# Attention on one core: rings of three PSUM banks, the shifted pass in two row tiles, and a padded copy of the queries for the maximum pass

## The chip, the cores and the metric

The kernel runs on one core of one Trainium2 chip. Its time is device microseconds of one execution. Three runs before the change gave 1063.51, 1061.12 and 1061.0 us, a median of 1061.12 us. One more execution was recorded by the hardware profiler: 1060.7 us, of which 1058.9 us lie between its first and its last instruction.

Five engines work in parallel, each on an instruction stream of its own, and wait for one another on semaphores: TensorE (PE; its weight loads are shown apart, as PEld), VectorE (DVE), ScalarE (ACT), GpSimd (POOL) and SyncE (SP), which only issues transfers. Matrix products land in PSUM, 8 banks of 128 x 512 fp32.

## The reference

The input x is 8 sequences of 512 tokens of 128 numbers. Three residual steps follow one another:

```python
x = x + 0.5 * ffn(layernorm(x))     # 8 experts, top 2, hidden 512
x = x + attention(layernorm(x))     # 16 heads of 8 numbers
x = x + 0.5 * ffn(layernorm(x))     # the same weights again

def attention(x):                   # all biases left out here
    q, k, v = x @ Wq.T, x @ Wk.T, x @ Wv.T      # 16 heads x 8
    scores = einsum('bqhd,bkhd->bhqk', q, k) * 8 ** -0.5
    return einsum('bhqk,bkhd->bqhd', softmax(scores), v) @ Wo.T
```

The change touches the attention step alone.

## The kernel before

**Phases.** PE, DVE, ACT, POOL and SP each run a first FFN phase (routing, 71 tiles of 128 tokens through their experts), then `attention()`, then the second FFN phase. Attention takes the sequences b = 0..7 one after the other. `sequences` writes out b = 0, loops over b = 1..4 and writes out 5, 6 and 7.

**Groups and steps.** The 16 heads of a sequence are four groups g of four heads j (`G`, `J`). A group is four steps c = 0..3 (`BT`); a step works on 128 keys of the group. So there are 128 steps, and the order of work within a step is written out by hand, for each engine on its own.

**Two passes over the scores.** Queries and keys are split into a high and a low fp32r part, and a head's 8 numbers stand on 32 rows as (high, low) x (high, low), so that one product of 128 x 512 gives the whole score. The *maximum pass* (`scores`, L883) puts 128 queries against all 512 keys of a head into one PSUM bank, and DVE takes the row's maximum (`maximum`, L1220). It runs two groups ahead. The *shifted pass* (`shifted`, L893) puts 128 keys against all 512 queries; two more rows of `qx` hold the negated maximum as high and low part, and two rows of ones in `kx` add it. All 128 rows are multiplied; those past the 34 used ones are zero. ACT turns two banks at a time into exponentials (`exps`, L690, 128 x 1024), and `values` (L905) multiplies them by v: four heads in four column tiles of 32.

**Banks.** `ps_st` is two places of two banks each for the shifted pass, `ps_s` is two banks for the maximum pass, `ps_acc` and `ps_spare` are one each. At the start of attention the maximum pass uses the first four banks (`ps_first`).

**PE's order in a step:** shifted (heads 0 and 1), scores, shifted (heads 2 and 3), scores, values of the step before, scores, one small task in `ps_spare`, scores. `SPARE` says which task: `turn_max` in (g, 0), the q and k projections of the next sequence in (0, 2) and (0, 3), and so on. The last two groups of the last sequence have no scores.

**From the maximum to the shifted pass.** `turn_max` (L867) turns a group's 16 columns of maxima with four transposes; ACT copies them as high part (`max_high_part`, L684), DVE subtracts for the low part (`max_done`, L1226); SP stores both to DRAM (`max_rows`, L565), waits until they are there, and reads them back into two rows of `qx` (L567). The first shifted product of a group waits for `max_in[g]`.

**How queries and keys get there.** For each sequence SP stores q and k (`store_qk`, L540) to DRAM. For each group `expand_qk` issues two transfers of q into `qx` (L549), each with two copies of 8 rows made by a stride of zero in front; two of k into `kx` (L552); and one from `qx` to `qx` (L554) that writes zeros over the maximum rows, as the maximum pass reads them too. It waits until the shifted pass that read the buffer last is through, and until k is stored. `store_qk` waits for all expansions of the sequence before. SP's order for sequence b is: expand (b, 3), max (b, 1), store q and k of b + 1, expand (b + 1, 0), max (b, 2), expand (b + 1, 1), max (b, 3), expand (b + 1, 2), max (b + 1, 0). Before the first step it is: store q, store k, expand (0, 0), (0, 1), (0, 2), max (0, 0).

**POOL** gathers the rows of later sequences (L423) meanwhile, adds, norms, and spreads v (`expand_v`).

## Time and profile before

| what | value |
|---|---|
| median of three runs | 1061.12 us (1061.0 to 1063.51) |
| profiled execution: time, span | 1060.7 us, 1058.9 us |
| granted TensorE clock, mean over the span | 0.892 |
| first to last product of the attention passes | 283.7 to 789.8 us |
| PE, DVE, ACT, POOL busy, share of the span | 82%, 66%, 53%, 40% |
| maximum pass L883 on PE | 512 products of 128 x 512 |
| shifted pass L893 on PE | 512 products of 128 x 512 |
| values L905 on PE | 1024 recorded products of 32 x 512 |

Times are us from the first instruction unless marked ns. A product's recorded time reaches past the start of the next, so the pace is read from one start to the next. A timeline row is a start, a length, the engine, the line, the operation, what it writes and reads, and how many followed one another; in brackets is the idle time before it and what ended it.

### The profile page before, as it was taken

The numbers are of one execution on the slowest core, as the hardware profiler recorded it, in microseconds if no ns is written. First come the engines' busy times: TensorE is split into PE (matmuls) and PEld (weight loads), VectorE is DVE, ScalarE is ACT, GpSimd is POOL, SyncE is SP. The second block draws the span as 40 slices with busy tenths as digits, with TensorE's granted clock in tenths as the row PEclk, the third lists the DMA queues.
The fourth block names the chain that finished last, engine by engine and source line by source line (L and its number), as shares of the span: only waits on it lengthen the run. The fifth ranks groups of instructions, "written<-read, shape, count | busy, mean of one in ns | idle before, by whom it ended". The sixth has DMA issues, their size and how long they took to land.

```text
span 1058.9 us, 20535 instructions
## 1 busy us (share of the span) xinstructions
PE 870.6 (82%) x5234; PEld 574.1 (54%) x5235; DVE 701.8 (66%) x1857; ACT 562.1 (53%) x1006; POOL 424.8 (40%) x476
## 2 busy tenths in 40 slices
PE   4447999981388998989899899999997479999980
PEld 1117999980144554545455455545533178887870
DVE  8885555540376887868788787878847954444446
ACT  2165666650025675656566565656673755555540
POOL 5575444427720421505133150200010767777770
PEclk9657999995669999989999999999997579999995
DMA  9101222210412221212213122121002011111118
GB/s 323 30 2 48 65 64 62 65 50 28 120 37 76 54 78 45 84 43 63 73 43 85 44 68 64 44 74 33 23 2 80 1 43 51 51 52 50 52 53 241
DMA packets 54621, 67.83 MB, mean 64 GB/s; under 512 B 8544, under 2 KB 42592, under 8 KB 52400
## 3 DMA queue, kind: packets, MB, share of 16 engines
q1 hardware_dynamic: 45712, 49.13, 15.8%
q0 software_dynamic: 8864, 18.17, 5.9%
q8 instruction: 20, 0.33, 0.1%
q14 instruction: 25, 0.20, 0.1%
HBM read 42.23 MB, written 24.51 MB: 63 GB/s over the span
## 4 chain that ended last, share of the span: by engine, by line
PE 52%; POOL 13%; DVE 11%; DMA 10%; issue 7%; ACT 4%; SPq 2%; DVEq 0%; POOLq 0%; ACTq 0%
PE psum L883 10%; PE psum L905 9%; PE psum L893 9%; PE psum L819 7%; PE psum L830 7%; POOL y_rows L517 6%; POOL xs L511 6%; DMA max_rows<-max_parts 5%; DVE neg_max L1220 3%; DVE xn L1067 2%; ACT tile_row L743 2%; PE psum L843 1%; DVE x L1181 1%; DMA qk_rows<-k_parts 1%; PE psum L867 1%
## 5 line engine op out<-in xcount | busy, mean ns | idle before, releaser
L1220 DVE TENSOR_REDUCE neg_max<-psum 128x1 f32<-128x512 f32 x512 | 337.5, 685 | 102.3 <-PE psum L883 101.4
L690 ACT ACTIVATE xn<-psum 128x1024 f32<-128x1024 f32 x256 | 250.9, 1022 | 140.5 <-PE psum L893 132.4
L883 PE MATMUL psum<-kx,qx 128*128 128x512 f32 x512 | 235.0, 475 | 4.5 <-DVE neg_max L1220 1.2
L893 PE MATMUL psum<-qx,kx 128*128 128x512 f32 x512 | 168.1, 413 | 21.6 <-DMA qx<-max_rows 20.0
L883 PEld LDWEIGHTS psum<-kx,qx 128*128 128x128 f32 x512 | 100.3, 198 | 143.3 <-DVE neg_max L1220 114.3
L511 POOL DMA_INDIRECT xs<-xn_rows,token x142 | 135.9, 957 | 99.7 <-PE psum L810 71.1
L819 PE MATMUL psum<-xsT,w_up 128*128 128x128 f32 x1136 | 158.8, 284 | 3.0
L830 PE MATMUL psum<-w_all,hT 128*128 x1136 | 158.7, 283 | 0.9 <-issue 0.3
L819 PEld LDWEIGHTS psum<-xsT,w_up 128*128 128x128 f32 x1136 | 141.1, 195 | 13.5 <-issue 8.7
L1164 DVE TENSOR_SCALAR hT<-psum,w_up 128x128 f32<-128x128 f32 x284 | 86.5, 347 | 93.2 <-PE psum L819 93.2
L658 ACT ACTIVATE hT<-psum,w_up 128x128 f32<-128x128 f32 x284 | 88.7, 363 | 107.0 <-PE psum L819 107.0
L830 PEld LDWEIGHTS psum<-w_all,hT 128*128 128x128 f32 x1136 | 138.7, 193 | 9.4 <-issue 5.1
L905 PE MATMUL psum<-xn,vx 128*32 128x512 f32 x1024 | 138.7, 614 | 0.4 <-ACT xn L690 0.4
L409 POOL COPY vx<-v_rows 128x128 f32<-128x128 f32 x32 | 9.0, 291 | 288.7 <-DVE v_rows L1212 261.1
L893 PEld LDWEIGHTS psum<-qx,kx 128*128 128x128 f32 x512 | 99.2, 198 | 45.7 <-issue 16.5
L649 ACT ACTIVATE w_up<-w_all 128x644 f32 x142 | 104.9, 740 | 28.5 <-issue 19.1
L1172 DVE TENSOR_TENSOR ys<-psum,w_up 128x128 f32<-128x128 f32 x142 | 41.5, 292 | 57.3 <-PE psum L830 57.3
L517 POOL DMA_INDIRECT y_rows<-ys,row_of x71 | 70.0, 986 | 22.2 <-issue 20.4
L423 POOL DMA_INDIRECT rows<-y_slots,slot_now x64 | 61.3, 958 | 23.4 <-issue 17.1
L500 POOL TENSOR_SCALAR in_lane<-lane,slot_lane 128x128 bf16<-128x128 bf16 x64 | 40.7, 653 | 41.9 <-DVE slot_tile L1116 22.5
L810 PE MATMUL psum<-ident,xs 128*128 128x128 f32 x142 | 42.5, 300 | 17.2 <-DMA xs<-xn_rows,token 9.6
L1155 DVE COPY xsT<-psum 128x128 f32<-128x128 f32 x142 | 40.6, 286 | 17.8 <-PE psum L810 13.6
(133 smaller groups left out, 751.7 us busy)
## 6 DMA issues: line engine op xcount, KB each, us to landing
qx<-qk_rows SPq DMA_DIRECT2D x64, 128.0 KB
kx<-qk_rows SPq DMA_DIRECT2D x64, 128.0 KB
w_all<-in_experts SPq DMA_DIRECT2D x8, 578.0 KB, 8.6
y_slots<-ys SPq DMA_DIRECT2D x71, 64.0 KB, 1.5
xn_rows<-xn SPq DMA_DIRECT2D x16, 256.0 KB, 2.6
qk_rows<-q_parts SPq DMA_DIRECT2D x8, 512.0 KB, 2.8
qk_rows<-k_parts SPq DMA_DIRECT2D x8, 512.0 KB, 2.8
xn<-y_rows SPq DMA_DIRECT2D x16, 256.0 KB, 4.4
```

The costliest lines, as they stand in the source:

```text
L511: nc.gpsimd.indirect_dma_start(xs[:, t % AHEAD, :], None, xn_rows, bass.IndirectOffsetOnAxis(ap=token[:, t:t + 1], axis=0)).then_inc(xs_in ...
L517: nc.gpsimd.indirect_dma_start(y_rows, bass.IndirectOffsetOnAxis(ap=row_of[:, m:m + 1], axis=0), ys[:, m % AHEAD, :], None).then_inc(y_out ...
L649: nc.scalar.activation(w_up[:, k % AHEAD, :], w_all[:, one(e), 0:W2_AT], ACT.Copy).then_inc(w_up_sb, 1)
L658: last = nc.scalar.activation(hT[:, b, c, :], ps_h[b][c], ACT.Relu, bias=w_up[:, k % AHEAD, B1_AT + c:B1_AT + c + 1])
L690: nc.scalar.activation(probs[:, c % 2, 2 * half:2 * half + 2, :], ps_st[half], ACT.Exp, scale=HD ** -0.5).then_inc(exp_sb, 1)
L819: mm = nc.tensor.matmul(ps_h[b][c], w_up[:, k % AHEAD, c * P:(c + 1) * P], xsT[:, b, :], start=True, stop=True)
L830: mm = nc.tensor.matmul(ps_y[b], hT[:, b, c, :], w_all[:, one(e), W2_AT + c * D:W2_AT + (c + 1) * D].rearrange("p e n -> p (e n)"), start= ...
L883: nc.tensor.matmul(banks[c % len(banks)], qx[:, g, j, c * P:(c + 1) * P], kx[:, g, j, :], start=True, stop=True).then_inc(s_ps, 1)
L893: mm = nc.tensor.matmul(ps_st[half][:, i, :], kx[:, g, j, c * P:(c + 1) * P], qx[:, g, j, :], start=True, stop=True)
L905: mm = nc.tensor.matmul(ps_acc[32 * j:32 * j + 32, :], vx[:, c, J * g + j, :], probs[:, c % 2, j, :], start=(c == 0), stop=(c == BT - 1))
L1164: last = nc.vector.tensor_scalar(hT[:, b, c, :], ps_h[b][c], w_up[:, k % AHEAD, B1_AT + c:B1_AT + c + 1], 0.0, ALU.add, ALU.max)
L1220: nc.vector.tensor_reduce(neg_max[:, g % 2, j, c:c + 1], banks[c % len(banks)], AX.X, ALU.max, negate=True).then_inc(s_max, 1)
```

## The change

- **Shifted pass in row tiles.** `kx` and `qx` now hold two heads above one another: heads 0 and 1 of a group on rows 0 to 33, heads 2 and 3 on rows 64 to 97. `shifted(b, g, c, t)` issues two products on 34 rows each, one on either half, into two banks.
- **Maximum pass on all rows.** It multiplies all 128 rows of `kx` with `qp`, a new copy of the queries that is zero on the half that a head doesn't use. `qp` has no maximum rows, so that the copy from `qx` to `qx` is dropped.
- **Rings of three.** Both passes have three banks in turn (`ring`). Exponentials are four instructions of 128 x 512 a step in place of two of 128 x 1024. The first two groups use six banks.
- **The maximum's way.** DVE splits the maxima before they are turned (`split_high`, `split_low`, each on 128 x 16), PE turns them with one transpose, ACT copies 32 x 128 (`max_out`), and SP writes them straight into `qx` in two transfers. `max_rows` and its wait are gone.
- **Expansions.** `expand_qk` issues twelve transfers in place of five: for each half and each (high, low) one of k, one of q into `qp` and one of q into `qx`.
- **PE's order in a step:** scores, shifted, scores, values of the step before, scores, shifted, scores, small task.
- **Constants.** POOL clears `qp` only; DVE fills `kx` with ones.

```diff
+TILE = 64
+ROW_TILES = P // TILE
+PAIRS = J // ROW_TILES
+ALL = SHIFT + 2
+RING = 3
...
-        qx = sb("qx", [P, G, J, S], F32R)
-        kx = sb("kx", [P, G, J, S], F32R)
+        qp = sb("qp", [P, G, J, S], F32R)
+        qx = sb("qx", [P, G, PAIRS, S], F32R)
+        kx = sb("kx", [P, G, PAIRS, S], F32R)
...
+        def ring(n):
+
+            places = [k % RING for k in range(J * BT * G - 1)] + [1]
+            back = 1
+            while places[n - back] != places[n]:
+                back += 1
+            return places[n], back
...
-                q_of, k_of = (qk_rows[i].rearrange("h (d g j) n -> g h d (j n)", d=HD, g=G)[g] for i in range(2))
-                for h in range(2):
-                    sp.dma_start(qx[2 * HD * h:2 * HD * (h + 1), g, :, :].rearrange("p j n -> p (j n)").bitcast(F32),
-                                 q_of[h].unsqueeze(0).to_broadcast([2, HD, J * S])).then_inc(qkx_in[g], 16)
-                for r in range(2):
-                    sp.dma_start(kx[2 * HD * r:2 * HD * (r + 1), g, :, :].rearrange("p j n -> p (j n)").bitcast(F32),
-                                 k_of).then_inc(qkx_in[g], 16)
-                sp.dma_start(qx[SHIFT:SHIFT + 2, g, :, :].rearrange("p j n -> p (j n)").bitcast(F32),
-                             qx[SHIFT + 2:SHIFT + 4, g, :, :].rearrange("p j n -> p (j n)").bitcast(F32)).then_inc(qkx_in[g], 16)
+                q_of, k_of = (qk_rows[w].rearrange("h (d g i t) n -> g i h d (t n)", d=HD, g=G, i=ROW_TILES)[g] for w in range(2))
+                for i in range(ROW_TILES):
+                    for h in range(2):
+                        at = slice(TILE * i + 2 * HD * h, TILE * i + 2 * HD * h + 2 * HD)
+                        q_wide = q_of[i, h].unsqueeze(0).to_broadcast([2, HD, PAIRS * S])
+                        sp.dma_start(kx[at, g, :, :].rearrange("p t n -> p (t n)").bitcast(F32), k_of[i]).then_inc(qkx_in[g], 16)
+                        sp.dma_start(qp[at, g, PAIRS * i:PAIRS * i + PAIRS, :].rearrange("p t n -> p (t n)").bitcast(F32),
+                                     q_wide).then_inc(qkx_in[g], 16)
+                        sp.dma_start(qx[at, g, :, :].rearrange("p t n -> p (t n)").bitcast(F32), q_wide).then_inc(qkx_in[g], 16)
...
-                sp.dma_start(max_rows.rearrange("h j n -> j h n"), max_parts[:].bitcast(F32)).then_inc(max_stored, 16)
-                wait_alone(sp, max_stored, 16 * (u + 1))
-                sp.dma_start(qx[SHIFT:SHIFT + 2, g, :, :].rearrange("p j n -> p (j n)").bitcast(F32),
-                             max_rows.rearrange("h j n -> h (j n)")).then_inc(max_in[g], 16)
+                for i in range(ROW_TILES):
+                    at = TILE * i + SHIFT
+                    sp.dma_start(qx[at:at + 2, g, :, :].rearrange("p t (c n) -> p (t c) n", c=BT).bitcast(F32),
+                                 max_parts[lines * i:lines * (i + 1), g % 2, :].bitcast(F32)).then_inc(max_in[g], 16)
...
+            def shifted(b, g, c, t):
+
+                if c == 0 and t == 0:
+                    pe.wait_ge(max_in[g], MAX_IN * (b + 1))
+                first = 16 * g + 4 * c + ROW_TILES * t
+                last_use = max(first + i - ring(first + i)[1] for i in range(ROW_TILES))
+                wait(pe, exp_sb, 64 * b + last_use + 1)
+                for i in range(ROW_TILES):
+                    rows_of = slice(TILE * i, TILE * i + ALL)
+                    nc.tensor.matmul(ps_st[ring(first + i)[0]], kx[rows_of, g, t, c * P:(c + 1) * P], qx[rows_of, g, t, :],
+                                     start=True, stop=True).then_inc(st_ps, 1)
...
                             for i in range(BT):
-                                if i < 2:
-                                    shifted(b, g, c, i)
-                                if i == 2 and c:
-                                    values(b, g, c - 1)
-                                elif i == 2 and not (first and g == 0):
-                                    values(b - (g == 0), (g - 1) % G, BT - 1)
-                                if i == 3:
-                                    spare_task(b, g, c, first, after)
                                 if ahead:
                                     scores(b + (g + 2) // G, (g + 2) % G, c, i)
+                                if i % 2 == 0:
+                                    shifted(b, g, c, i // 2)
+                                if i == 1 and c:
+                                    values(b, g, c - 1)
+                                elif i == 1 and not (first and g == 0):
+                                    values(b - (g == 0), (g - 1) % G, BT - 1)
+                            spare_task(b, g, c, first, after)
```

## Rows read from the trace of the kernel before

**Rows 1.** The chain that ended last, in order of time: start, length, what.

```profile
385.95 2.81 DMA qk_rows<-k_parts
392.29 6.90 DMA max_rows<-max_parts
399.27 1.89 DMA qx<-max_rows
401.29 1.22 PE psum L893 x2
```

**Rows 2.** The shifted pass by its line: what ended PE's idle time (us, times).

```profile
  DMA qx<-max_rows: 29.9, 10
```

**Rows 3.** PE's timeline, one step of group 1.

```profile
387.49 0.62 PE L893 MATMUL psum<-qx,kx 128*128 128x512 f32 x2
387.96 0.40 PE L883 MATMUL psum<-kx,qx 128*128 128x512 f32 x1
...
388.65 0.39 PE L883 MATMUL psum<-kx,qx 128*128 128x512 f32 x1
388.97 1.07 PE L905 MATMUL psum<-xn,vx 128*32 128x512 f32 x8
389.97 0.50 PE L883 MATMUL psum<-kx,qx 128*128 128x512 f32 x1
...
390.97 0.62 PE L893 MATMUL psum<-qx,kx 128*128 128x512 f32 x2
```

**Rows 4.** PE's timeline, the two values that stand around a wait between groups.

```profile
395.93 1.07 PE L905 MATMUL psum<-xn,vx 128*32 128x512 f32 x8
...
404.14 1.09 PE L905 MATMUL psum<-xn,vx 128*32 128x512 f32 x8
```

**Rows 5.** SP's timeline: the transfers issued for one group.

```profile
389.00 1.30 SPq L549 DMA_DIRECT2D qx<-qk_rows  x2
390.35 1.01 SPq L552 DMA_DIRECT2D kx<-qk_rows  x2
391.40 0.60 SPq L554 DMA_DIRECT2D qx<-qx  x1
```

**Rows 6.** Stretches: length, busy time of PE, PEld, DVE, ACT, POOL; clock, DMA share, GB/s.

```profile
401.29:463.07 61.78, 58.77 (x316) 32.05 (x317) 49.42 (x89) 38.53 (x44) 17.83 (x21) 0.97 0.23 63
...
393.00:398.00 5.00, 5.00 (x36) 3.02 (x29) 3.80 (x8) 2.50 (x3) 0.00 (x0) 1.00 0.13 49
```

**Rows 7.** Transfers by what they write and read: count and size of one.

```profile
qx<-qk_rows SPq DMA_DIRECT2D x64, 128.0 KB
...
qx<-qx SPq DMA_DIRECT2D x32, 16.0 KB
```

**Rows 8.** PE's timeline in the last group, whose steps have no scores.

```profile
776.85 1.30 PE L893 MATMUL psum<-qx,kx 128*128 128x512 f32 x4
778.09 1.07 PE L905 MATMUL psum<-xn,vx 128*32 128x512 f32 x8
779.08 1.27 PE L893 MATMUL psum<-qx,kx 128*128 128x512 f32 x4
```

**Rows 9.** Groups of instructions: count, busy us, mean ns of one, idle before.

```profile
L690 ACT ACTIVATE xn<-psum 128x1024 f32<-128x1024 f32 x256 | 250.9, 1022 | 140.5 <-PE psum L893 132.4 <-issue 4.7
...
L893 PEld LDWEIGHTS psum<-qx,kx 128*128 128x128 f32 x512 | 99.2, 198 | 45.7 <-issue 16.5 <-DMA qx<-max_rows 9.9 <-ACT xn L690 3.9
...
L697 ACT ACTIVATE acc_sb<-psum 128x512 f32<-128x512 f32 x32 | 19.1, 598 | 10.7 <-PE psum L905 10.3
```

**Rows 10.** SP's timeline at the start of attention.

```profile
269.94 1.44 SPq L549 DMA_DIRECT2D qx<-qk_rows  x2
...
296.40 0.26 SPq L565 DMA_DIRECT2D max_rows<-max_parts  x1
```

**Rows 11.** PE's timeline at the start of attention: first scores, first shifted product.

```profile
283.69 8.63 PE L883 MATMUL psum<-kx,qx 128*128 128x512 f32 x16 [1.00 <-DMA qx<-qx]
...
305.92 1.22 PE L893 MATMUL psum<-qx,kx 128*128 128x512 f32 x2 [1.60 <-DVE neg_max L1220]
```

More of the change, by code:

```diff
@@ L224, in build @@
         max_sb = sem("max_sb")
+        max_low = sem("max_low")
         st_ps = sem("st_ps")
@@ L720, in run @@
                                 turn_attn_out(b - 1)
-                            exps(b, g, c, 0)
-                            exps(b, g, c, 1)
-                            if c == 0 and not (first and g == 0):
-                                acc_done(b - (g == 0), (g - 1) % G)
+                            for j in range(J):
+                                exps(b, g, c, j)
+                                if j == 1 and c == 0 and not (first and g == 0):
+                                    acc_done(b - (g == 0), (g - 1) % G)
                 sequences(act, run)
@@ L875, in turn_acc, with scores @@
                 mm.then_inc(acc_turned, 1)
-            def scores(b, g, j, c, banks=ps_s):
+            def scores(b, g, j, c, first_at=None):
                 if j == 0 and c == 0:
@@ L881, in scores @@
                 block = 16 * (4 * b + g) + 4 * j + c
-                wait(pe, s_max, block - len(banks) + 1)
-                nc.tensor.matmul(banks[c % len(banks)], qx[:, g, j, c * P:(c + 1) * P], kx[:, g, j, :],
-                                 start=True, stop=True).then_inc(s_ps, 1)
-            def shifted(b, g, c, half):
-                if c == 0 and half == 0:
-                    pe.wait_ge(max_in[g], 16 * (b + 1))
-                wait(pe, exp_sb, 2 * (16 * b + 4 * g + c) + half - 1)
-                for i in range(2):
-                    j = 2 * half + i
-                    mm = nc.tensor.matmul(ps_st[half][:, i, :], kx[:, g, j, c * P:(c + 1) * P], qx[:, g, j, :],
-                                          start=True, stop=True)
-                mm.then_inc(st_ps, 1)
+                if first_at is None:
+                    place, back = ring(16 * g + 4 * j + c)
+                    bank = ps_s[place]
+                else:
+                    bank, back = ps_first[first_at % len(ps_first)], len(ps_first)
+                wait(pe, s_max, block - back + 1)
+                nc.tensor.matmul(bank, qp[:, g, j, c * P:(c + 1) * P], kx[:, g, j % PAIRS, :],
+                                 start=True, stop=True).then_inc(s_ps, 1)
+            def shifted(b, g, c, t):
[8 more added lines that the diff above has]
+                                     start=True, stop=True).then_inc(st_ps, 1)
             def values(b, g, c):
                 u = 4 * b + g
-                pe.wait_ge(exp_sb, 2 * (4 * u + c) + 2)
+                pe.wait_ge(exp_sb, 4 * (4 * u + c) + 4)
                 if c == 0:
@@ L1283, in run @@
                         ahead = not (after == 0 and g >= 2)
+                        splits = tasks(g, 0, first, after) == "turn_max"
+                        if splits:
+                            split_high(b + (g + 1) // G, (g + 1) % G)
                         for c in range(BT):
@@ L1287, in run @@
                                 finish(b, at // 4, tasks(at // 4, at % 4, first, after))
+                            if splits and c == 0 and not ahead:
+                                split_low(b + (g + 1) // G, (g + 1) % G)
                             for i in range(BT):
@@ L1290, in run @@
                                     maximum(b + (g + 2) // G, (g + 2) % G, c, i)
+                                if splits and ahead and c == 0 and i == 0:
+                                    split_low(b + (g + 1) // G, (g + 1) % G)
                             if after == 0 and g == G - 1 and c < CHUNKS - 1:
```

103 lines of the change are left out of this document (51 added, 52 removed).

## The prediction

> **What bounds the kernel now.** I read the chain that ended last first, then the waits of the shifted pass, PE's timeline of one step, SP's timeline of one group, and the moved bytes by stretch. The reader is to see two things.
>
> Inside a group PE is the bound. In a stretch of one sequence, 61.78 us for 16 steps, PE is busy 58.77 us, DVE 49.42 and ACT 38.53 [rows 6]. One step takes 390.97 - 387.49 = 3.48 us [rows 3], and its pieces start one right after another. Two shifted products take 0.47 us from start to start, so 0.23 each, and so does a score. At the edges of the values it is slower: 0.32 from the score before to the values, 1.00 for the values.
>
> Between groups 1 and 2 of each sequence PE waits for the maxima. The chain shows why [rows 1]: k is stored at 385.95, landed 2.81 later; the store of the maxima issued at 392.29 lands only 6.90 later, although it is 16 KB; the read back takes 1.89; the first shifted product starts at 401.29. From k's store to that product are 15.34 us. The values on either side stand 8.21 us apart [rows 4] where a step takes 3.48. Over the kernel PE idles 29.9 us for it [rows 2].
>
> What makes the 16 KB late is the expansion ahead of it. SP issues two transfers of q, two of k and the copy from `qx` to `qx` from 389.00 on [rows 5]. From 393 to 398 the DMA share is 0.13, that is two of 16 engines, moving 49 GB/s [rows 6]. Five us at 49 GB/s are 245 KB, nearly the two q transfers of 128 KB (262,144 bytes) [rows 7]. These are the ones with two copies by a stride of zero in front. So q goes through two engines alone, and what is issued behind waits there. The Trainium skill, DMA: Bandwidth & Descriptors, section on why a DMA increments its semaphore by 16, has the rule: the engine count divides the slowest dimension, and the lowest-numbered engines are taken, so that a leading broadcast of two copies is confined to two. By that rule, the trace agrees.
>
> **Part 1, the expansions (the largest term).** Before, q moves 2 x 128 KB a group [rows 7]: 262 / 49 = 5.35 us on the two engines. After, four pairs of `qp` and `qx` make eight transfers with the same two copies in front, 16 rows of half the length, 64 KB each: 524 KB, 10.7 us. The dropped copy of 16 KB saves 0.3. So what is behind an expansion lands 5.0 us later. Issuing costs 0.65 us for a q and 0.5 for a k [rows 5], 7.2 us for twelve; that lies under the 10.7 us of data. The k transfers take the two engines as long as before: half the rows' length, twice the count.
>
> **Part 2, the maximum's way.** One trip in place of two: the read back and its issue, 401.29 - 399.27 = 2.0 us [rows 1], are gone. The two new transfers have two rows as destination, so they go behind q on the same engines.
>
> At the boundary, k's store to first shifted product becomes 15.34 - 2.0 + 5.0 = 18.3 us, +3.0. Seven sequences store a next k: **+21 us**. Nothing in PE's step shortens this, as it counts from k's store, in the last step of group 0; the four steps of group 1 lie under it. In the other groups the expansion is issued about 1 us ahead of the group, and the maxima, landing before at 10.2 us after its issue (389.00 to 399.2) [rows 1, 5], land at about 10.2 + 5.0 = 15.2: 14.2 us after the group starts, against four steps of 3.48 plus up to 0.4 for a projection, 13.9 to 14.3. Just hidden, at no cover left. The gathers of rows by POOL share the engines and make one of the four later still, that of group 3, issued in group 0; its wait lies again under that of k's store. Cost 0.
>
> **Part 3, the start.** Three expansions stand ahead of the first maxima; the first is issued at 269.94, the maxima at 296.40, with the queue clear [rows 10]. The first scores start at 283.69 on landing of the first expansion, the first shifted product at 305.92 after DVE's 32 maxima [rows 11]. The first landing moves by 5.0, and all behind it: lower bound +5.0. The third moves by 15, from 296.4 at the latest to 311.4, and two more us give 313.2: upper bound +7.3. I take **+6 us**. The lost clearing of half of `kx` on POOL and the refilled rest lie in the first FFN phase, under POOL's waits; with no cover that would be a gain of some us.
>
> **Part 4, PE's step.** No product on row tiles is in the trace; the nearest rows are the column tiles of the values. Bounds of what a pair costs: if the two run at once with no loss, 0.23 us in place of 0.47, so -0.24 a pair, -0.47 a step, 3.0 us. If they don't and each island between full products costs what the values' does, it is dearer. Where steps have no scores, four shifted products and the values' turn take 779.08 - 776.85 = 2.23 us [rows 8]; four at 0.23 and the values' 1.00 are 1.92; so a round trip into another tile form costs about 0.3 us; in the full step it is 0.09 ahead of the values [rows 3], 0.2 if as much lies behind. The new order makes two more islands a step: +0.4 to +0.6, less 0.47: -0.07 to +0.13. I take +0.07, as the pair's second weight load and the wait for banks (below) can only add. Dearest is a pair whose second weight load, 0.2 us [rows 9], is exposed as well: two a step, 0.4 more, 3.9 us. The Trainium skill, TensorEngine Tiling (Array Packing), Key Properties, says that changing the tiling mode drains TensorE: the rule speaks against alternating the modes six times a step; its section on the theoretical speedup gives up to 2x for two row tiles, which would be the step of 3.0.
>
> Steps that lie under no transfer: groups 0, 2 and 3 of seven sequences, 84, and eight of the last: 92 x 0.07 = **+6 us**.
>
> **Part 5, the rest of the step.** ACT: 598 ns for 128 x 512 against 1022 for 128 x 1024 [rows 9]; four against two add at most 4 x 0.598 - 2 x 1.022 = 0.35 us, with 38.53 of 61.78 busy [rows 6] room enough. A ring of three lets only one exponential be open while a pair is made: the pair of the next step needs the third one of this step. From that pair's start to the next are a score, a task and a score, some 1.0 us; weights, product and 0.6 us of exponential are 1.2. That wait, 0 to 0.25 us a step, is why I go above the middle. DVE: the subtraction and the wait for ACT fall away, two small ones come; it stays near 49 of 61.78, a floor of 3.0 us a step. Three banks in place of two save nothing where PE has no idle time. The last group gains no more: its 2.23 us is near ACT's 4 x 0.55.
>
> **Sum** against the profiled execution's own 1060.7 us (0.4 under the median of the runs): 21 + 6 + 6 = 33, so 1094 us.
>
> **Rivals.**
>
> *Pairs overlap, switches are free.* Step 3.0. For: 34 of 128 rows each. Against: the edges of the values. Group 2 gains 4 x 0.47 = 1.9 us seven times, eight steps of the last sequence 3.8. Groups 0 and 3 gain nothing: the transfers land 14.2 us after they start, and q's store waits for all expansions. 1060.7 + 27 - 17 = 1071 us. That is the mark of this case: steps of 3.0 and a kernel no faster.
>
> *The step grows to 3.9.* Loads one after another, exposed at each change, and the ring's wait. 92 x 0.42 = 39: 1060.7 + 27 + 39 = 1127 us.
>
> *Faster: q is spread over all engines.* If the new transfers of q, whose rows are half as long and in a tensor laid out otherwise, no longer crowd on two engines, the landing is set by SP's issuing: 3.05 + 7.2 + 2.0 = 12.3 us from k's store in place of 15.34: -21 us over seven, 1040 us, and with a step of 3.0 for all 128 steps down to about 985. It decides from where the second half of q costs less than the 2.0 us of the saved trip. Against: the zero stride stands in front as before.
>
> *No change.* The step falls by just what the transfers take; needs a gain of 27 us in 92 steps, 0.3 each, with no floor at 14.2 us.
>
> **Chances.** Forecast 0.45 (its own range 1081 to 1105: step -0.07 to +0.2), step 3.0 0.20, step 3.9 0.17, faster 0.13, no change 0.05. Slower by over 0.3%, about what a measurement can tell from no change, is the sum of the first three: 0.82; within 0.3% 0.05; faster 0.13. The range takes the first three, 1066 to 1127.
>
> **What would show it.** Right: a stretch of about 10 us at a DMA share of 0.13 and 49 GB/s behind each expansion; shifted products waiting for the two new transfers in seven places, some 18 us after k's store; first shifted product near 312; steps in groups 2 of 3.5 us, with gaps of 0.1 us at each change of tile form. Wrong: q data that ends within 3 us of its last issue (then far faster); steps of 3.0 or 3.9 in PE's timeline; waits for `max_in` in all groups, which the step's floor of 14.2 us would make; a clock lower than now in the attention stretch, as the row tiles fill less of the array, which no row here can tell.

## The result, and the profile after

The changed kernel takes 1158.85 us, median of four runs (1144.58 to 1171.04), beside 1062.13 us for the kernel before on the same chip (median of four, 1061.0 to 1063.51). The ratio is 1.082, 95% interval 1.0739 to 1.0901: slower, as forecast, but the median is 32 us beyond the upper end of the range. The ratio, here and below, compares fast runs alone; of the kernel after these are 1144.58 and 1154.02, as the other two (1163.67 and 1171.04, at a lower mean clock) count as slow. The profiled execution took 1154.02 us, 93.3 more than the one before (1060.7), with a mean granted clock of 0.836 in place of 0.892.

The page of the kernel after first: busy time by engine, the clock in 40 slices, and the two lines of the passes (busy us, mean ns of one, idle time before them and its releaser).

```profile
PE 951.4 (83%) x5138; PEld 542.9 (47%) x5139; DVE 690.3 (60%) x1889; ACT 572.4 (50%) x1262; POOL 414.7 (36%) x474
...
PEclk9659999955558989989898568698995759999995
...
L898 PE MATMUL psum<-kx,qp 128*128 128x512 f32 x512 | 277.6, 566 | 35.3 <-DMA qx<-qk_rows 34.8
...
L910 PE MATMUL psum<-qx,kx 34*128 34x512 f32 x512 | 144.6, 561 | 6.1 <-ACT xn L702 5.1
```

PE idles 34.8 us for the expansion, about what it idled for the maxima before [rows 2], so the waits alone can't be the 93 us. PE is busy for 83% of a span that is longer. Its products are slower, and the clock row says where: fives in the middle of attention, where one would look for nines.

**Where the 93.3 us are.** Up to the first turn of x, the kernel after is 10.2 us *ahead* (249.14 against 259.30). From there to the first shifted product it takes 52.0 us in place of 46.6, +5.4. From that product to the end of the passes it takes 581.3 us in place of 483.9, +97.4. The rest is +0.7.

**The boundary between groups 1 and 2.** SP's timeline of the kernel after, from the store of k on:

```profile
400.55 0.38 SPq L555 DMA_DIRECT2D qk_rows<-k_parts  x1
403.58 0.33 SPq L567 DMA_DIRECT2D kx<-qk_rows  x1
...
409.88 0.59 SPq L570 DMA_DIRECT2D qx<-qk_rows  x1
410.65 1.32 SPq L578 DMA_DIRECT2D qx<-max_parts  x2
```

And PE's timeline of the kernel after beside it: one full step, the wait, and the values behind it.

```profile
404.17 0.49 PE L898 MATMUL psum<-kx,qp 128*128 128x512 f32 x1
404.60 0.50 PE L910 MATMUL psum<-qx,kx 34*128 34x512 f32 x2
405.03 0.51 PE L898 MATMUL psum<-kx,qp 128*128 128x512 f32 x1
...
407.00 1.07 PE L921 MATMUL psum<-xn,vx 128*32 128x512 f32 x8
407.99 0.49 PE L898 MATMUL psum<-kx,qp 128*128 128x512 f32 x1
...
418.67 0.79 PE L898 MATMUL psum<-kx,qp 128*128 128x512 f32 x1 [4.61 <-DMA qx<-qk_rows]
...
420.83 1.94 PE L921 MATMUL psum<-xn,vx 128*32 128x512 f32 x8
```

Issuing twelve expansions takes 6.9 us (403.58 to 410.47); the data take longer. From 410.00 to 412.87, with all twelve issued and the next ones not yet begun, the DMA share is 0.14 at 53 GB/s, near the 0.13 and 49 of the prediction; before and behind that, bursts lie on top of it. The score at 418.67 is ahead of the shifted product in the new order, and it is what ends the wait, 18.12 us after k's store (16.9 to 19.0 at the six boundaries with a wait); the shifted product, for which the prediction had 18.3, starts at 419.38, 18.83 us after it.

The step at full clock is 407.99 - 404.17 = 3.82 us, not 3.48 [rows 3] and not the predicted 3.55. The two products of a pair do run at once: score, pair and next score start 0.43 apart. But 0.43 is what every product behind a change of form takes to the next start, where two full ones stand 0.23 apart. A pair costs 0.43 instead of the 0.47 of two shifted products, and the score behind it 0.43 instead of 0.23.

PEld's timelines show what the 0.2 us are. The first line is of the kernel after, at a change of form, the second of the kernel before, between two full products.

```profile
404.60 0.18 PEld L910 LDWEIGHTS psum<-qx,kx 34*128 34x128 f32 x2 [0.24 <-issue]
387.77 0.19 PEld L883 LDWEIGHTS psum<-kx,qx 128*128 128x128 f32 x1
```

In one form the load at 387.77 is over when its product starts at 387.96 [rows 3]; it lies under the product before. At a change of form the load starts at 404.60 together with the record of its product. So a weight load of 0.18 to 0.19 us lies open there, nearly the whole of the 0.20, as far as the modelled ends of products let one tell. Both loads of a pair fit into one such 0.18.

**The clock.** Windows of the kernel after (length, busy time of PE, PEld, DVE, ACT, POOL, clock, DMA share, GB/s), behind the wait that ended near 626, and at the end of the passes:

```profile
630.00:640.00 10.00, 10.00 (x28) 4.11 (x28) 5.12 (x10) 3.98 (x8) 0.00 (x0) 0.50 0.09 36
...
670.00:680.00 10.00, 9.89 (x27) 4.02 (x27) 5.00 (x9) 4.34 (x8) 0.10 (x1) 0.50 0.04 8
680.00:690.00 10.00, 10.00 (x47) 3.53 (x46) 6.32 (x11) 5.65 (x12) 4.80 (x5) 0.86 0.21 65
...
866.00:883.00 17.00, 13.96 (x54) 3.53 (x50) 2.92 (x19) 8.62 (x16) 1.64 (x1) 0.50 0.00 1
```

PE's timeline of the same stretch, one step of the kernel after at half clock:

```profile
634.11 1.94 PE L921 MATMUL psum<-xn,vx 128*32 128x512 f32 x8
...
640.88 1.94 PE L921 MATMUL psum<-xn,vx 128*32 128x512 f32 x8
```

PE had waited 3.80 us before this stretch, and then ran almost without a gap, yet the granted clock stays at half, 1.2 GHz, until 683, 57 us long. A step takes 6.77 us there. The first sequence starts with 54 us of it (301 to 355), and behind the wait of 3.41 us that ends at 715 it lasts until 737. The other four boundary waits, which are longer (4.22 to 5.47 us), are followed by 5 to 11 us at half clock. In the kernel before the clock is back 3 to 7 us after a wait of 2.6 to 3.6. From 864 on, in the last group, whose steps have no scores, the clock falls although no wait of PE in that group before it reached 1 us.

SP's timeline of the kernel after separates the two causes, as the stores of k mark the sequences.

```profile
540.48 0.38 SPq L555 DMA_DIRECT2D qk_rows<-k_parts  x1
...
608.51 0.38 SPq L555 DMA_DIRECT2D qk_rows<-k_parts  x1
...
698.01 0.38 SPq L555 DMA_DIRECT2D qk_rows<-k_parts  x1
```

A sequence whose clock recovers takes 68.03 us, against about 61.8 before; the one that contains the stretch from 626 to 683 takes 89.5. Seven times 68.03 - 61.8 are 44 us. The remaining 54 of the 97.4 are left to the half clock, less some 3 us of slower steps in the last sequence: where steps have no scores, PE waits 0.56 to 0.78 us a step for an exponential of ACT, and a step takes 2.67 us (858.69 to 861.36) in place of 2.23 [rows 8].

**The first phase.** DVE's and POOL's timelines of the kernel before, at the norming of the input:

```profile
17.01 2.13 DVE L1067 TENSOR_SCALAR xn<-x,meanvar,rstd 128x128 f32<-128x128 f32 x8
...
21.49 20.27 DVE L1067 TENSOR_SCALAR xn<-x,meanvar,rstd 128x128 f32<-128x128 f32 x16
...
23.27 6.97 POOL L399 MEMSET qx<- 128x8192 f32 x1
30.30 3.54 POOL L400 MEMSET kx<- 128x4096 f32 x1
33.90 6.95 POOL L402 MEMSET kx<- 2x8192 f32 x1
```

and of the kernel after:

```profile
21.50 10.78 DVE L1083 TENSOR_SCALAR xn<-x,meanvar,rstd 128x128 f32<-128x128 f32 x16
...
23.29 7.06 POOL L417 MEMSET qp<- 128x8192 f32 x1
```

The same sixteen operations of DVE take 20.27 us beside three clearings on POOL and 10.78 beside one, and PE waits for the norming. Two clearings less are 10.5 us of POOL and 9.5 us of DVE.

### The profile page after: what moved, and what is told of

Its sections match the earlier page's. It is cut to its first block, busy times and chain, and to the rows that moved or that the text cites. A ratio compares the mean times of both kernels' runs of the same rounds, so it can differ in the third digit from the quotient of the medians.

```text
span 1152.3 us, 20809 instructions
## 1 busy us (share of the span) xinstructions
PE 951.4 (83%) x5138; PEld 542.9 (47%) x5139; DVE 690.3 (60%) x1889; ACT 572.4 (50%) x1262; POOL 414.7 (36%) x474
## 4 chain that ended last, share of the span: by engine, by line
PE 56%; POOL 12%; DMA 9%; issue 7%; DVE 6%; SPq 5%; ACT 4%; DVEq 0%; ACTq 0%; POOLq 0%
PE psum L898 15%; PE psum L921 11%; PE psum L910 9%; PE psum L830 7%; PE psum L841 6%; DMA qx<-qk_rows 6%; POOL y_rows L532 6%; POOL xs L526 5%; SPq L568 2%; DMA qk_rows<-k_parts 2%; ACT tile_row L754 2%; SPq L570 2%; PE psum L854 2%; SPq L567 1%; DVE x L1197 1%
## 5 line engine op out<-in xcount | busy, mean ns | idle before, releaser
L702 ACT ACTIVATE xn<-psum 128x512 f32<-128x512 f32 x512 | 277.8, 595 | 250.0 <-PE psum L910 248.1
L898 PE MATMUL psum<-kx,qp 128*128 128x512 f32 x512 | 277.6, 566 | 35.3 <-DMA qx<-qk_rows 34.8
L898 PEld LDWEIGHTS psum<-kx,qp 128*128 128x128 f32 x512 | 108.6, 216 | 239.9 <-issue 137.1
L921 PE MATMUL psum<-xn,vx 128*32 128x512 f32 x1024 | 162.5, 712 | 1.2 <-ACT xn L702 1.2
L910 PE MATMUL psum<-qx,kx 34*128 34x512 f32 x512 | 144.6, 561 | 6.1 <-ACT xn L702 5.1
L830 PEld LDWEIGHTS psum<-xsT,w_up 128*128 128x128 f32 x1136 | 140.9, 195 | 13.2 <-issue 7.8
L910 PEld LDWEIGHTS psum<-qx,kx 34*128 34x128 f32 x512 | 53.5, 205 | 95.5 <-issue 57.3
```

The lines of the kernel that those rows point to most:

```text
L702: nc.scalar.activation(probs[:, c % 2, j, :], ps_st[place], ACT.Exp, scale=HD ** -0.5).then_inc(exp_sb, 1)
L830: mm = nc.tensor.matmul(ps_h[b][c], w_up[:, k % AHEAD, c * P:(c + 1) * P], xsT[:, b, :], start=True, stop=True)
L898: nc.tensor.matmul(bank, qp[:, g, j, c * P:(c + 1) * P], kx[:, g, j % PAIRS, :], start=True, stop=True).then_inc(s_ps, 1)
L910: nc.tensor.matmul(ps_st[ring(first + i)[0]], kx[rows_of, g, t, c * P:(c + 1) * P], qx[rows_of, g, t, :], start=True, stop=True).then_inc( ...
L921: mm = nc.tensor.matmul(ps_acc[32 * j:32 * j + 32, :], vx[:, c, J * g + j, :], probs[:, c % 2, ROW_TILES * (j % PAIRS) + j // PAIRS, :], s ...
```

## The experiments

Times are medians, with the lowest and highest run; each call had the kernel before on its own chip (1058.87, 1057.95 and 1061.82 us in the three calls).

### Are two engines the price of the expansion? Copies innermost

a_spread, the kernel after with the broadcast copies of q inside the rows, not in front, and k's rows in the same order. It computes the same; in b_spread the same edit stands in the kernel before, at L549 and L552.

```diff
-q_wide = q_of[i, h].unsqueeze(0).to_broadcast([2, HD, PAIRS * S])
+q_wide = q_of[i, h].unsqueeze(1).to_broadcast([HD, 2, PAIRS * S])
-... k_of[i]).then_inc(qkx_in[g], 16)
+... k_of[i].rearrange("h d m -> d h m")).then_inc(qkx_in[g], 16)
```

> The changed kernel with one edit: the two copies of q (and the two parts of k) stand innermost in place of outermost, so that each transfer's slowest dimension is 8 in place of 2 and the rows of a group lie in another order; the result is the same. Theory A (the transfers on two engines make the long wait between groups, and the wait makes the clock fall): the wait after k's store falls from 18.1 us to about 12, the half clock goes with it, and of the 93 us lost about 26 (transfers) and 45 (clock) come back: 1075 to 1090 us. Rival B (the row tiles alone keep the clock low, whatever the waits): only the transfers come back, 1120 to 1130 us. Rival C (the engine count is not set by the order of the dimensions): no change, 1145 to 1165 us.

> The kernel before with the same edit: copies innermost, k's rows in the same order. Theory A: the wait of 2.7 us between groups 1 and 2 and the 1.4 us that the half clock costs behind it disappear in each of seven sequences, and nothing else moves: 1062 - 29 = 1033 us. Rival C: no change, 1062 us.

a_spread took 1063.3 us in two runs and 1087 in two, at mean clocks of about 0.90 and 0.88, so no ratio is given. Theory A had 1075 to 1090; the rivals' 1120 and more are excluded. b_spread took 1025.92 us (1025.26 to 1026.2), ratio 0.969, 0.9661 to 0.9719, 7 us below what was expected. SP's timeline of b_spread:

```profile
443.74 0.30 SPq L565 DMA_DIRECT2D max_rows<-max_parts  x1
447.07 0.26 SPq L567 DMA_DIRECT2D qx<-max_rows  x1
```

The read back is issued 3.3 us after the store of the maxima, where the store alone took 6.90 to land [rows 1]: the store no longer lands late. No wait between groups is left, and a sequence takes 57.45 us. So the two engines cost the kernel before 33 us, and the kernel after 91 (1154.02 less 1063.29, the profiled executions) or some 70 against a_spread's longer runs, with the half clock behind the waits counted in. In a_spread the longest wait for an expansion is 1.2 us and a sequence takes 62.05 us, 61.1 of it 16 steps of 3.82.

### The row tiles undone

a_full, the kernel after with the shifted product on all 128 rows, from `qp`, into which the maxima are written; two copies inside `qp` keep the rows of the other heads' maxima clear. `qx` is still loaded, so the amount that is expanded stays.

```diff
-kx[rows_of, g, t, c * P:(c + 1) * P], qx[rows_of, g, t, :],
+kx[:, g, t, c * P:(c + 1) * P], qp[:, g, j, :],
```

> The changed kernel with the row tiles undone: the shifted pass multiplies all 128 rows, with the padded queries, into whose rows the maxima are now written; the queries of the row tiles are still loaded, though no longer read, so that the transfers are the same, plus two of 16 KB that clear the maximum rows. Rings, order and the maximum's way stay. Theory A (switching between tile forms costs 0.2 us each and makes the step 3.8 in place of 3.5 us; the row tiles also keep the clock from recovering after a wait): the step falls to 3.5 us or a little less, the clock recovers within 4 us of a wait, 1154 - 31 - 45 = 1078 us, up to 1090. Rival B (the long waits alone keep the clock low): the step falls, the half clock stays, 1115 to 1125 us. Rival C (the small exponentials or the ring of three are what is slow): 1145 us or more.

1094.21 us (1092.43 to 1098.05), ratio 1.0345, 1.0307 to 1.0384. PE's timeline of a_full:

```profile
404.83 0.79 PE L902 MATMUL psum<-kx,qp 128*128 128x512 f32 x1 [6.23 <-DMA qp<-qp]
...
407.03 1.94 PE L925 MATMUL psum<-xn,vx 128*32 128x512 f32 x8
...
411.70 1.06 PE L925 MATMUL psum<-xn,vx 128*32 128x512 f32 x8
...
415.19 1.06 PE L925 MATMUL psum<-xn,vx 128*32 128x512 f32 x8
```

The wait is longer than in the kernel after, 6.23 us, but the clock is back 5 us later: the second group of values takes 1.06 again, and the step behind it 3.49. So it is at each of its seven boundaries (5 to 6 us). Theory A, a lower clock through row tiles, gains, and the row tiles cost 61 us (1154.02 less 1093.18, the profiled executions) beside transfers that are the same but for the two small copies. The time is 4 us above what was expected; second waits of 1.1 to 1.6 us at the start of group 0 had not been counted.

### The amount alone, in the kernel before

b_load, the kernel before with each transfer of q issued a second time, into rows 64 to 95 of `qx`, which don't matter.

```diff
+sp.dma_start(qx[64 + 2 * HD * h:64 + 2 * HD * (h + 1), g, :, :]...,
+             q_of[h].unsqueeze(0).to_broadcast([2, HD, J * S])).then_inc(qkx_in[g], 16)
```

> The kernel before with each transfer of q issued a second time, into rows 64 to 95 of the queries, which meet zeros of the keys: the result is the same, and the two engines carry 524 KB of q a group in place of 262. Nothing else changes. Theory A (transfer term as predicted, +5.3 us a boundary, as the second trip of the maxima is kept, and about 5 at the start; the clock recovers as before, as there are no row tiles): 1062 + 7 x 5.3 + 5 = 1104 us, up to 1112. Rival B (a longer wait alone makes the clock stay at half): 1130 us or more. Rival D (the doubled load is hidden): 1062 us.

1136.55 us (1134.99 to 1137.0), ratio 1.0731, 1.0698 to 1.0764. PE's timeline of b_load:

```profile
386.49 0.74 PE L895 MATMUL psum<-qx,kx 128*128 128x512 f32 x2 [2.91 <-DMA qx<-max_rows]
...
415.05 1.06 PE L907 MATMUL psum<-xn,vx 128*32 128x512 f32 x8
425.42 1.22 PE L895 MATMUL psum<-qx,kx 128*128 128x512 f32 x2 [7.74 <-DMA qx<-max_rows]
428.27 1.32 PE L907 MATMUL psum<-xn,vx 128*32 128x512 f32 x8
```

At the boundary the price was right: values 13.2 us apart in place of 8.2 [rows 4], +5.0, and 20.57 us from k's store to the product. But at 386.49, the start of group 0, a second wait stands that was to be "just hidden". It and the steps at half clock behind it make a sequence 72.05 us, +10.3 where +5 was expected. The time is beyond theory A's 1112 and where rival B had it, but it did not come by B's mechanism, a clock that sticks: behind waits of up to 8.46 us it is back within 3 to 6 us, and steps run at 3.48 again.

### More rows in the row tiles

a_rows64, the kernel after with 64 rows in each product of a pair in place of 34. The added rows are cleared in `qx`, which costs 3.5 us in the first phase (first turn of x at 252.67). In the kernel after the rows 34 to 63 aren't read; here they hold ones in `kx`, so that they add zero.

```diff
-rows_of = slice(TILE * i, TILE * i + ALL)
+rows_of = slice(TILE * i, TILE * i + TILE)
```

> The changed kernel with each row tile's product on 64 rows in place of 34: rows 34 to 63 of the keys are ones and those of the queries zeros, so the result is the same; one more clearing on POOL at the start, about +5 us. Transfers, waits and changes of form as in the changed kernel. If the clock stays at half after a wait because few rows of the array are fed in the shifted pass, it recovers sooner: 1154 + 5 - 20 to -40 = 1120 to 1140 us. If it stays because of the gaps at each change of form, nothing changes: 1145 to 1175 us.

1105.38 us (1104.15 to 1108.32), ratio 1.0459, 1.042 to 1.0499: below both expectations, on the side of the clock. PE's timeline of a_rows64 at the boundary near 612, then windows behind it:

```profile
612.40 0.79 PE L899 MATMUL psum<-kx,qp 128*128 128x512 f32 x1 [3.42 <-DMA qx<-qk_rows]
```

```profile
618.00:622.00 4.00, 4.00 (x14) 1.32 (x14) 2.02 (x3) 2.30 (x5) 0.00 (x0) 0.50 0.13 51
622.00:626.00 4.00, 4.00 (x24) 1.69 (x20) 2.80 (x7) 2.12 (x4) 0.00 (x0) 0.96 0.06 20
...
822.00:838.00 16.00, 10.89 (x71) 3.38 (x67) 4.76 (x33) 11.08 (x21) 3.93 (x3) 1.00 0.01 1
```

Same products, same waits (3.4 to 5.5 us), same steps of 3.82 at full clock. Only the clock differs: it is back within 10 us of every wait, the longest of them the one shown, it stays at 2.4 GHz through the last group (822 to 838), where the kernel after had 1.2, and the four runs lie within 4 us (1104.15 to 1108.32), all of them 36 us or more below every run of the kernel after. The half clock that 34 rows bring thus cost 1154.0 - (1105.4 - 3.5) = 52 us of the kernel after's profiled execution (43 of its shortest run).

### Fewer changes of tile form

a_merge, a_spread with the order scores, scores, shifted, values, shifted, scores, scores, small task. Each step now changes form four times in place of six (the expectation below counts eight in the kernel after; in the code there are six).

```diff
-if i % 2 == 0:
-    shifted(b, g, c, i // 2)
+if i == 1:
+    shifted(b, g, c, 0)
 ...
+if i == 1:
+    shifted(b, g, c, 1)
```

a_merge_rows64 is a_merge with the 64 rows of a_rows64.

> The changed kernel with the copies innermost (as in the earlier run, whose steps took 3.82 us and which had no long waits between groups) and PE's order changed: score, score, shifted, values, shifted, score, score, task. Products that follow one another in another tile form start 0.43 us after the one before, in one form 0.23: two of the eight changes of form in a step go. Theory (each change costs 0.2 us): the step falls to 3.42 us, less what the second pair waits for the first exponential (it needs about 1.2 us after the first pair, the values give 1.0): 3.4 to 3.6, over some 120 steps -25 to -45 us against 1063: 1018 to 1038 us. Rival (the order of the forms is nothing, the 34-row products are slow by themselves): no change, 1063 us.

> The changed kernel with copies innermost, the order score, score, shifted, values, shifted, score, score, task, and the row tiles' products on 64 rows. It differs from the merged run by the rows alone. Theory (34 rows keep the clock at half after a wait; with 64 it recovers): the runs lie within 3 us of each other, where without it they went from 1048 to 1063, at about 1048 + 4 = 1052 us. Rival (the scatter comes from elsewhere): it stays.

a_merge took 1054.19 us (1047.58 to 1063.44), ratio 0.9972, 0.9939 to 1.0005, and missed the expected 1018 to 1038. PE's timeline of a_merge:

```profile
448.66 1.06 PE L922 MATMUL psum<-xn,vx 128*32 128x512 f32 x8
449.65 0.49 PE L911 MATMUL psum<-qx,kx 34*128 34x512 f32 x2
450.08 0.73 PE L899 MATMUL psum<-kx,qp 128*128 128x512 f32 x2
```

The second pair starts 1.00 us behind the values, as a score does elsewhere, the score behind it 0.43 later, and the two scores from 450.08 on make way for the next product at 450.65, 0.57 later, where one score takes 0.34; so the second score costs only 0.23. The step is 3.57, from pair to pair (444.66 to 448.23). So it is the change of form that costs 0.2 us, not the score. What the order gives is partly lost to DVE, on PEld's timeline:

```profile
447.80 0.19 PEld L899 LDWEIGHTS psum<-kx,qp 128*128 128x128 f32 x1 [0.20 <-DVE neg_max L1240]
```

Four scores now follow one another with only the small task between them, and the load of the fourth waits for DVE's maximum to free a bank; that is most of the 0.15 by which the step exceeds the expected 3.42. PE itself waits some 1.3 us of a sequence for DVE, 1.0 for an expansion and only 0.2 for ACT, on whose exponentials the second pair had been expected to wait. A sequence falls to 60.36 us from a_spread's 62.05. a_merge_rows64 took 1047.83 (1045.7 to 1048.95), ratio 0.9874, 0.9841 to 0.9907: its four runs lie within 3 us, as expected, where those of a_merge lie within 16, or nine of the ten within 10. The theory that the scatter is the clock's is borne out; a_rows64, on the same chip as a_merge, lay within 4, but four runs each are few to show it.

### Row tiles against full rows with the transfers out of the way

a_spread_full is a_full with the edit of a_spread. a_drop is the same without the transfers into `qx`, which nothing reads there.

```diff
-sp.dma_start(qx[at, g, :, :].rearrange("p t n -> p (t n)").bitcast(F32), q_wide).then_inc(qkx_in[g], 16)
```

> The changed kernel with the copies innermost and the row tiles undone (all 128 rows with the padded queries, the row tiles' queries still loaded), so that it differs from the run with the copies innermost by the row tiles alone, and neither has long waits. Theory (changes of form cost 0.34 us a step, net of the pair's overlap): 1063 - 41 = 1022 us, and all runs alike, as the clock no longer stays at half after the wait at the start. Rival (rings of three and small exponentials cost the time): 1055 us or more.

> The run with the copies innermost and the row tiles undone, without the queries of the row tiles, which nothing read: ten transfers a group in place of fourteen, 6.7 us of issuing in place of 10.1. There the boundary still cost some 4 us, as SP was not through with its list (a wait of 2.2 us and the slow steps behind it). Theory: that wait goes, 7 x 4.2 = 29 us, from 1052 to 1023 us. Rival (rings of three and small exponentials are slower by themselves): 1040 us or more.

a_spread_full took 1052.35 us (1051.59 to 1055.08), ratio 0.9953, 0.9937 to 0.9969, 30 above what was expected. SP's timeline of a_spread_full, and PE's:

```profile
504.39 0.74 SPq L567 DMA_DIRECT2D kx<-qk_rows  x1
...
513.54 0.61 SPq L574 DMA_DIRECT2D qp<-qp  x1
514.34 1.30 SPq L583 DMA_DIRECT2D qp<-max_parts  x2
```

```profile
515.88 0.49 PE L903 MATMUL psum<-kx,qp 128*128 128x512 f32 x1 [2.16 <-DMA qp<-qp]
```

Once the data are spread, SP's issuing is the bound: fourteen transfers take 9.8 us, 504.39 to 514.15, and PE starts 2.3 us after the issue of the last copy. a_drop has ten, 7.0 us, and took 1025.97 us (1025.82 to 1026.21), ratio 0.9673, 0.9644 to 0.9703, near the 1023 expected, with no wait between groups and 57.5 us a sequence. Against a_spread, 62.05 a sequence and 1063.3 at best, that is the price of the row tiles with nothing else to wait for: 37 us in all, of which 26 lie ahead of the last store of k, 4.5 a sequence, and 12 behind it. There a_spread's clock falls to half as well, at 773, in the last group, so that part of the 12 is the clock's.

b_spread's sequences take 57.45 us, so rings of three and four exponentials a step cost nothing where a step has scores. In the last sequence they do. PE's timeline of a_drop there:

```profile
743.30 0.70 PE L913 MATMUL psum<-qp,kx 128*128 128x512 f32 x2 [0.54 <-ACT xn L705]
```

PE waits some 0.5 us a step for an exponential, where b_spread, with two banks to an exponential, has no such wait. From the last store of k to the first product behind attention a_drop takes 100.0 us, b_spread 96.2.

### The maximum's way alone

b_max, the kernel before with the change's way of the maxima: split by DVE, one transpose, one copy by ACT, one transfer into `qx`.

```diff
-sp.dma_start(max_rows.rearrange("h j n -> j h n"), max_parts[:].bitcast(F32)).then_inc(max_stored, 16)
-wait_alone(sp, max_stored, 16 * (u + 1))
-sp.dma_start(qx[SHIFT:SHIFT + 2, g, :, :]..., max_rows...).then_inc(max_in[g], 16)
+sp.dma_start(qx[SHIFT:SHIFT + 2, g, :, :]..., max_parts[:, g % 2, :].bitcast(F32)).then_inc(max_in[g], 16)
```

> The kernel before with the new way of the maxima alone: DVE splits ahead of the turn, one transpose in place of four, one transfer straight into the queries in place of a store to DRAM and a load. Transfers of q and all products as before. Theory: the boundary wait falls by the second trip, 2.0 us in each of seven sequences, and a step with a turn loses 0.17 us, 31 of them: 1060 - 14 - 5 = 1041 us. Rival (the one trip takes as long as the two, since it waits behind q): no gain at the boundary, 1055 us. Rival (DVE's split, which waits for all 16 maxima, comes too late): slower than 1060 us.

1053.12 us (1050.23 to 1056.72), ratio 0.9959, 0.9939 to 0.9979: near the 1055 of the first rival. SP's timeline of b_max, and PE's:

```profile
448.29 0.38 SPq L540 DMA_DIRECT2D qk_rows<-k_parts  x1
...
454.40 0.63 SPq L560 DMA_DIRECT2D qx<-max_parts  x1
```

```profile
462.92 0.73 PE L884 MATMUL psum<-qx,kx 128*128 128x512 f32 x2 [2.33 <-DMA qx<-max_parts]
```

From k's store to the product are 14.63 us in place of 15.34 (medians over the seven boundaries: 14.57 and 15.26). From the issue of the one trip to the product are 8.5 us, as it waits behind q's whole data; with two trips they were 9.0 [rows 1]. Of the 2.0 us that a trip was to save, 0.7 came.

### The clearing moved, and all that helps together

b_const, the kernel before, whose POOL starts clearing when the norming is done; b_all, the kernel before with b_max, b_spread and b_const.

```diff
+pool.wait_ge(xn_ready, TT // 4)
 step(nc.gpsimd.memset(qx[:].bitcast(F32), 0.0))
```

> The kernel before with one wait: POOL clears queries and keys only once DVE has normed all tokens. In the trace of before 16 of DVE's norming instructions take 20.3 us beside the clearing, 10.8 in the changed kernel, where only 7 us of clearing are left. Theory (the two engines hold each other up, and the norming is on the path of the first phase): the 16 take 4.3 us, about 1060 - 16 = 1044 us, less whatever the clearing now does to the routing: 1044 to 1052. Rival (the routing on DVE suffers as much): 1060 us.

> The kernel before with three edits together: copies innermost, the maxima's new way, clearing behind the norming. Theory: 1026 with the first alone, -6 for the turns (one transpose in 31 steps), -8 to -16 for the clearing: 1005 to 1013 us, the fastest of all. Rival (the gains overlap): 1020 us.

b_const took 1044.77 us (1043.1 to 1046.09), ratio 0.9847, 0.9814 to 0.988. DVE's timeline of b_const:

```profile
21.49 4.19 DVE L1068 TENSOR_SCALAR xn<-x,meanvar,rstd 128x128 f32<-128x128 f32 x16
```

4.19 us in place of 20.27, and 17 us less in the end: all of it was on the path. POOL's first clearing takes 6.93 us there and 6.97 beside the norming, so it is DVE that stands still, not POOL. b_all took **1011.53 us** (1010.85 to 1013.86), ratio 0.9545, 0.9513 to 0.9576, within the 1005 to 1013 expected. It is the fastest kernel here, and it has no row tiles.

## Why the prediction was wrong

The direction was right, and so was the mechanism of the largest term in the sum, the expansions. But the term that turned out largest was not in the sum, and the size of the step was missed too; the time was off by 65 us, and the range by 32.

**The step that failed: the granted clock.** It stood in the text as a last remark, "a clock lower than now in the attention stretch, as the row tiles fill less of the array, which no row here can tell", with no price, no chance and no part in the range. It was the largest term: 52 us by a_rows64, some 51 by the periods between the stores of k. What the remark says of the cause is what the runs bear out, though it was a guess when it was made: with 34 rows the clock may stay at 1.2 GHz for most of a sequence behind a wait, with 64 rows (a_rows64) or all (a_full) it is back within 10 and 6 us. A price was to be had as a bound, by an estimate from rows: at half clock the work of PE takes up to twice its time, and PE is busy 58.77 us of a sequence [rows 6], so each sequence that doesn't recover is up to 59 us. A range that held that case would have held the result.

**Part 1, the expansions: right.** +5.0 us behind each, as b_load shows at the boundary, and crowded by the copies in front, as b_spread shows by moving them. The Trainium skill, DMA: Bandwidth & Descriptors, section on why a DMA increments its semaphore by 16, has the rule that the number of engines is one that divides the slowest dimension. By that rule, the trace agrees: with the slowest dimension 8 in place of 2 the DMA share is 0.25 to 0.59 from 441 to 446 in b_spread and 0.03 behind it, with no stretch at 0.13, and the wait is gone.

**Part 2: the sum right, a term wrong.** k's store to the first shifted product was put at 18.3 and is 18.83, and 18.12 to the score ahead of it. But the saved trip is worth 0.7 us (b_max), not 2.0; the trips' cost lay in waiting behind q, and one trip waits for q as well as two. The product that waits is now a score, and it waits for the expansion itself, not for the maxima behind it. That the other groups are "just hidden, cost 0" holds in the kernel after, but probably only because its steps are longer than forecast; with steps of 3.48 waits of 1.1 to 1.6 us appear there in a_full, and of up to 3.0 in b_load, which keeps the second trip.

**Part 3, the start: right for attention, wrong for the clearing.** +5.4 against +6. The clearing on POOL was costed at nothing, with some us of gain if it had no cover; it gave 10.2 us. The clearing itself was not waited for; DVE's norming ran beside it and was slowed. That stood in the trace in plain sight: operations of 128 x 128 at 1.27 us each (20.27 / 16), while the eight just before took 2.13 in all.

**Part 4, the step: too small.** +0.34 us in place of +0.07, above the range of -0.07 to +0.2 given to the forecast and below the rival's +0.42. The values' edge was taken for a round trip of 0.3 us, and two more round trips for 0.4 to 0.6. Row tiles cost 0.2 at each change, 0.43 from start to start in place of 0.23, so the two round trips are 0.8. Of the 0.23 that two products at once save, entering the form takes 0.20 back, and leaving it is then a loss: 0.16 a pair, two pairs a step. Per sequence the boundary and the steps were put at 3.0 + 0.8 = 3.8 us and were 6.2. The Trainium skill, TensorEngine Tiling (Array Packing), Key Properties, says that a change of tiling mode drains TensorE; the trace agrees, with 0.2 us at each change.

**Part 5: right where steps have scores.** There DVE, ACT and the ring cost nothing that shows, and of the "0 to 0.25 us a step" hardly anything came. In the last group, of which the prediction said only that it gains no more, the step grew from 2.23 to 2.67 us, with waits for ACT; they are most of the 5.1 us that the pairs wait for ACT in the whole kernel after.

**The rivals.** Steps of 3.0 would need changes that are free. Steps of 3.9 is nearest in its mechanism, loads exposed at each change, but the two loads of a pair don't come one after another, and it too has no term for the clock. Its 1127 us less the 10 of the first phase is 1117; the rest is not the clock alone, as its 66 us for boundaries, start and steps were 49. Spreading q makes a kernel faster, but the change doesn't spread it. In sum: 27 us were predicted for boundaries and steps, 44 came; +6 at the start, +5.4 came; the first phase gave back 10.2; and 52 us of clock had no line in the sum. That the sum came out too low by 65 and not by more is in part luck, as the unforeseen gain of the first phase made up for some of it.

## What to carry to other kernels

A term that no row can price is not a term of zero: where the change alters how PE's array is filled, put a sequence at half clock into the range. Row tiles that alternate with full products lost here, as each change of form cost 0.20 us and a pair saved 0.23; by these two numbers several pairs in a row could win, which no run here tries. Look first at what the chain waits behind: an order of a broadcast's dimensions, and a clearing beside another engine's work, were worth 33 and 17 us here.

## What the runs showed of the hardware

- Behind a boundary wait of 3.4 to 6.6 us the clock returned after 5 to 6 us with shifted products on all rows (a_full), after 4 to 10 with pairs of 64 rows (a_rows64), and after 5 to 57 with pairs of 34 rows (kernel after), though the scores are on all rows in each case. In the last group, without scores, it fell with 34 rows (kernel after, a_spread) and not with 64. Why the same kernel sometimes recovers soon and sometimes late stays open.
- Between full products of 128 x 512 and pairs of row tiles a weight load of 0.18 to 0.19 us lies open at each change of form (kernel after), which in one form lies under the product before (kernel before).
- DVE's norming from SBUF to SBUF all but stands still while POOL clears: 4.19 us alone, 10.78 beside one clearing of 7.06, 20.27 beside three of 17.5 in all. What DVE loses (6.6 and 16.1 us) is nearly all of POOL's time. The Trainium skill, SBUF — State Buffer, Who interferes with whom, has the rule that the two engines share a pair of ports which one holds for a whole instruction, and that a `tensor_scalar` can be of the kind that takes it. By that rule, the trace agrees.
- SP issues a transfer of 64 KB in 0.33 to 0.40 us (k) or 0.59 to 0.67 (q) in the kernel after and in 0.65 to 0.74 with the copies innermost, so that fourteen transfers became a bound of their own, 9.8 us in a_spread_full.
